# First stage of a decoder layer: one order of parts for each engine in place of one shared order

## The edit

Each engine gets a list of its own. Lists hold the same parts as before; some have a lag one larger (seg2, seg3, y1 to y3, gates, sumsq, softmax, prob_T, attended, res2), and GpSimd's norm_y and norm_b one smaller. GpSimd's list for the last iterations goes.

```diff
@@ -289,33 +289,36 @@
 
 
 
-        SCHEDULE = (
-            ("load_x", -1), ("load_ctx", 0), ("load_w1", 1), ("dt", 0),
-            ("conv0", 0), ("gate_T1", 1), ("silu0", 0), ("xbc0", 0), ("gate_T_out", 1),
-            ("conv1", 0), ("norm1", 2), ("mixed", 1), ("silu1", 0), ("xbc1", 0), ("res1", 1),
-            ("x2_T", 2), ("x2_T_out", 2), ("w2_high", 2), ("w2_low", 2), ("conv2", 0), ("silu2", 0), ("row_high", 2), ("xbc2", 0),
-            ("logits", 2), ("conv3", 0), ("split_x", -1), ("top", 2), ("silu3", 0), ("k", 1), ("norm0", 1),
-            ("k_out", 1), ("xbc3", 0), ("z0", 0), ("z_tanh0", 0), ("chosen", 2), ("z_gate0", 0),
-            ("v", 1), ("z1", 0), ("z_tanh1", 0), ("z_gate1", 0), ("seg0", 0), ("decay0", 0), ("seg1", 0),
-            ("decay1", 0), ("ranks", 2), ("top_exp", 2), ("v_out", 1), ("turn_x", 0), ("xdt", 0), ("slots", 2),
-            ("weight", 2), ("x1_T", 1), ("x1_T_out", 1), ("cb", 0), ("cb_masked", 0),
-            ("q", 1), ("q_out", 1), ("seg2", 0), ("seg3", 0), ("mix0", 0), ("y0", 0), ("mix1", 0), ("y1", 0),
-            ("w1_high", 1), ("positions", 2), ("decay2", 0), ("mix2", 0), ("scores", 1), ("decay3", 0),
-            ("neg_max", 1), ("softmax", 1), ("y2", 0), ("mix3", 0), ("gate0", 0), ("w1_low", 1), ("load_w2", 1),
-            ("y3", 0), ("prob_T", 1), ("prob_T_out", 1), ("gate_T0", 0), ("gate1", 0), ("sumsq", 0), ("attended", 1), ("res2", 1))
-        POOL_SCHEDULE = (
-            ("norm_y", 1), ("norm_b", 2), ("adt0", 0), ("send2", 3), ("norm_a", 1), ("split_x", -1), ("send3", 3),
-            ("adt1", 0), ("send0", 2), ("send1", 2))
-        POOL_TAIL = (
-            ("norm_y", 1), ("norm_b", 2), ("norm_a", 1), ("send2", 3), ("send3", 3), ("send0", 2), ("send1", 2))
+        LOADS = (
+            ("load_x", -1), ("load_ctx", 0), ("load_w1", 1), ("load_w2", 1))
+        PE_ORDER = (
+            ("seg2", 1), ("y1", 1), ("seg3", 1), ("y2", 1), ("prob_T", 2), ("y3", 1), ("attended", 2),
+            ("gate_T0", 1), ("gate_T1", 1), ("conv0", 0), ("mixed", 1), ("conv1", 0), ("conv2", 0),
+            ("x2_T", 2), ("conv3", 0), ("logits", 2), ("z0", 0), ("k", 1), ("v", 1), ("seg0", 0), ("z1", 0),
+            ("ranks", 2), ("x1_T", 1), ("cb", 0), ("q", 1), ("seg1", 0), ("turn_x", 0), ("scores", 1),
+            ("y0", 0))
+        ACT_ORDER = (
+            ("decay2", 1), ("softmax", 2), ("decay3", 1), ("prob_T_out", 2), ("sumsq", 1), ("gate_T_out", 1),
+            ("w2_high", 2), ("silu0", 0), ("silu1", 0), ("silu2", 0), ("split_x", -1), ("x2_T_out", 2),
+            ("row_high", 2), ("silu3", 0), ("z_tanh0", 0), ("k_out", 1), ("w1_high", 1), ("z_tanh1", 0),
+            ("x1_T_out", 1), ("decay0", 0), ("q_out", 1), ("top_exp", 2), ("decay1", 0))
+        DVE_ORDER = (
+            ("gate0", 1), ("w1_low", 2), ("gate1", 1), ("res2", 2), ("res1", 1), ("dt", 0), ("norm1", 2),
+            ("w2_low", 2), ("xbc0", 0), ("xbc1", 0), ("norm0", 1), ("xbc2", 0), ("top", 2), ("chosen", 2),
+            ("v_out", 1), ("xbc3", 0), ("slots", 2), ("z_gate0", 0), ("z_gate1", 0), ("cb_masked", 0),
+            ("positions", 2), ("mix0", 0), ("xdt", 0), ("neg_max", 1), ("mix1", 0), ("weight", 2), ("mix2", 0),
+            ("mix3", 0))
+        POOL_ORDER = (
+            ("adt0", 0), ("norm_a", 1), ("send2", 3), ("send3", 3), ("adt1", 0), ("split_x", -1), ("send0", 2),
+            ("norm_y", 0), ("norm_b", 1), ("send1", 2))
         FIRST_LOOPED = 3
 
-        def group_loop(eng, parts_of, schedule=SCHEDULE, tail=SCHEDULE):
-
-
-            def iteration(g, p, schedule=schedule):
-                for part, lag in schedule:
-                    if part not in parts_of or isinstance(g, int) and not 0 <= g - lag < GROUPS:
+        def group_loop(eng, parts_of, order):
+
+
+            def iteration(g, p):
+                for part, lag in order:
+                    if isinstance(g, int) and not 0 <= g - lag < GROUPS:
                         continue
                     parts_of[part](g - lag, (p - lag) % 2)
 
@@ -326,7 +329,7 @@
                 iteration(2 * i + 2, 0)
             iteration(GROUPS - 1, (GROUPS - 1) % 2)
             for g in range(GROUPS, GROUPS + 3):
-                iteration(g, g % 2, tail)
+                iteration(g, g % 2)
 
         def read_plan(plan, at, n, engine, max_val):
 
...
-            group_loop(sp, {"load_x": load_x, "load_w1": load_w(w1T, 0), "load_w2": load_w(w2T, 2), "load_ctx": load_ctx})
+            group_loop(sp, {"load_x": load_x, "load_w1": load_w(w1T, 0), "load_w2": load_w(w2T, 2), "load_ctx": load_ctx}, LOADS)
...
-                       POOL_SCHEDULE, POOL_TAIL)
+                              "norm_b": norm_b} | {f"send{t}": rows_of(t) for t in range(GT)}, POOL_ORDER)
...
```

More of the change, by code:

```diff
@@ L587, in _ @@
                               "adt1": lambda g, p: spread_adt(g, p, 1), "norm_y": norm_y, "norm_a": norm_a,
-                              "norm_b": norm_b} | {f"send{t}": rows_of(t) for t in range(GT)},
-                       POOL_SCHEDULE, POOL_TAIL)
+                              "norm_b": norm_b} | {f"send{t}": rows_of(t) for t in range(GT)}, POOL_ORDER)
             limit = pool.to_reg(TOPK * TOKENS - 1)
@@ L766, in _ @@
                        | {f"silu{c}": silu(c) for c in range(4)} | {f"z_tanh{h}": z_tanh(h) for h in range(2)}
-                       | {f"decay{t}": decays(t) for t in range(GT)})
+                       | {f"decay{t}": decays(t) for t in range(GT)}, ACT_ORDER)
             def gelus(j, b, ex):
@@ L1108, in _ @@
                        | {f"xbc{c}": silu(c) for c in range(4)} | {f"z_gate{h}": z_gates(h) for h in range(2)}
-                       | {f"mix{t}": mix(t) for t in range(GT)} | {f"gate{h}": gates(h) for h in range(2)})
+                       | {f"mix{t}": mix(t) for t in range(GT)} | {f"gate{h}": gates(h) for h in range(2)}, DVE_ORDER)
             plan, n_plan = sem("plan"), [0]
@@ L1456, in _ @@
                        | {f"conv{c}": conv(c) for c in range(4)} | {f"z{h}": z_proj(h) for h in range(2)}
-                       | {f"seg{t}": segments(t) for t in range(GT)} | {f"y{t}": outputs(t) for t in range(GT)})
+                       | {f"seg{t}": segments(t) for t in range(GT)} | {f"y{t}": outputs(t) for t in range(GT)},
+                       PE_ORDER)
             pe.wait_ge(sem("carry"), GROUPS)
```

## The computation

```python
zxbcdt = einsum('bld,ed->ble', x, in_proj_w)              # z, xBC, dt
xBC = silu(conv1d(xBC, conv_w) + conv_b)                  # x_part, B_part, C_part
dt = softplus(dt + dt_bias)
state = state * exp(A * dt_t) + (x_t * dt_t) * B_t        # scan over 128 tokens, 4 heads
y = (state . C_t) + x_part * D
y = y * silu(z); y = y * rsqrt(mean(y * y) + EPS) * norm_w
x = layernorm(x + y @ out_proj_w.T)                       # x1
attn = softmax((x @ Wq + bq) @ (ctx @ Wk + bk).T) / sqrt(128)
x = layernorm(x + attn @ (ctx @ Wv + bv))                 # x2
logits = -|x - keys|^2 + x @ rw.T + rb; topv, topi = top_k(logits, 4)
fused = sum_k softmax(topv)_k * (gelu(x @ w1[topi_k] + b1) @ w2[topi_k] + b2)
x = layernorm(x + fused)
```

## The kernel as it stood

| | before |
|---|---|
| time, median of 3 (us) | 682.69 |
| profiled execution: time, span (us) | 683.18, 681.3 |
| mean granted TensorE clock, share of full speed | 0.906 |
| busy TensorE, VectorE, ScalarE, GpSimd (us) | 537.7, 466.2, 356.8, 407.1 |
| row sends of GpSimd, line 580 (us busy, count) | 131.0, 128 |

### Its profile

The page is one execution under the profiler, slowest core; times in us unless marked ns, Lnnn a source line. Parts: engine busy times, 40 slices in busy tenths (PEclk is TensorE's granted clock), DMA queues, the critical chain, the costliest instruction groups (busy, mean ns, idle before and its releaser), DMA issues.

```text
span 681.3 us, 17490 instructions
## 1 busy us (share of the span) xinstructions
PE 537.7 (79%) x5099; PEld 472.2 (69%) x5100; DVE 466.2 (68%) x1217; ACT 356.8 (52%) x802; POOL 407.1 (60%) x438
## 2 busy tenths in 40 slices
PE   3999999899999999953208999999999999992000
PEld 3878888777777787742107889889899899892000
DVE  1855687687878787873815787787787787782675
ACT  0445565465656565632206667667667667670133
POOL 5233245768686868667762665665565566664564
PEclk9999999899999999975557999999999999997555
DMA  7021122323232322222583322232232223222894
GB/s 259 16 56 57 48 72 75 96 81 100 77 105 73 105 68 82 64 74 78 114 123 75 83 79 65 79 87 71 72 89 72 80 74 85 81 63 65 232 279 136
DMA packets 82581, 62.83 MB, mean 92 GB/s; under 512 B 14506, under 2 KB 72498, under 8 KB 82417
## 3 DMA queue, kind: packets, MB, share of 16 engines
q1 hardware_dynamic: 62498, 39.68, 21.7%
q0 software_dynamic: 9280, 17.08, 8.1%
q10 hardware_dynamic: 10768, 5.66, 3.4%
HBM read 38.99 MB, written 25.46 MB: 95 GB/s over the span
## 4 chain that ended last, share of the span: by engine, by line
PE 53%; DVE 13%; POOL 13%; issue 12%; DMA 5%; ACT 2%; SPq 1%; POOLq 0%; ACTq 0%; DVEq 0%
POOL rows_dram L580 9%; PE bank L1257 8%; PE bank L1258 8%; PE bank L1259 8%; PE bank L1504 6%; PE bank L1503 6%; PE bank L1505 5%; DMA arena<-parts_dram 3%; PE bank L1477 3%; POOL rstd L551 2%; PE bank L1265 2%; PE bank L1507 1%; PE bank L1349 1%; DMA arena<-in_xT_dram 1%; DVE x L966 1%
## 5 line engine op out<-in xcount | busy, mean ns | idle before, releaser
L599 POOL DMA_INDIRECT parts_dram<-arena x160 | 159.5, 997 | 109.6 <-issue 60.5
L776 ACT ACTIVATE arena<-bank,b_s 128x256 f32<-128x256 f32 x320 | 132.5, 465 | 73.1 <-DVE arena L1171 61.6
L580 POOL DMA_INDIRECT rows_dram<-rows,pos x128 | 131.0, 1023 | 60.4 <-issue 35.3
L1503 PE MATMUL bank<-w,arena 128*128 x640 | 122.9, 220 | 1.8 <-DVE arena L1171 1.8
L1504 PE MATMUL bank<-w,arena 128*128 x640 | 122.2, 220 | 0.0
L1505 PE MATMUL bank<-w,arena 128*128 x640 | 121.7, 219 | 0.0
L1257 PE MATMUL bank<-arena,w_hi 128*128 128x256 f16 x320 | 88.3, 276 | 0.4
L1259 PE MATMUL bank<-arena,w_hi 128*128 128x256 f16 x320 | 88.1, 275 | 0.0
L1258 PE MATMUL bank<-arena,w_lo 128*128 128x256 f16 x320 | 88.1, 275 | 0.0
L1180 DVE TENSOR_TENSOR arena<-bank,arena 128x256 f32<-128x256 f32 x80 | 33.9, 424 | 59.6 <-PE bank L1505 59.6
L1503 PEld LDWEIGHTS bank<-w,arena 128*128 128x128 f16 x640 | 62.5, 98 | 6.9 <-issue 4.4
(11 more groups left out here) (223 smaller groups left out, 1322.9 us busy)
## 6 DMA issues: line engine op xcount, KB each, us to landing
arena<-rows_dram SPq DMA_DIRECT2D x80, 130.0 KB, 2.3
arena<-parts_dram SPq DMA_DIRECT2D x32, 256.0 KB, 5.0
w_stage<-in_w1T_dram SPq DMA_DIRECT2D x16, 256.0 KB, 3.8
w_stage<-in_w2T_dram SPq DMA_DIRECT2D x16, 256.0 KB, 3.0
parts_dram<-arena POOLq DMA_INDIRECT x160
arena<-in_xT_dram SPq DMA_DIRECT2D x4, 512.0 KB, 6.9
xT_g<-in_xT_dram SPq DMA_DIRECT2D x8, 256.0 KB, 3.8
arena<-in_x_dram SPq DMA_DIRECT2D x8, 256.0 KB, 3.0
```

The source lines that it names most:

```text
L580: pool.indirect_dma_start(rows_dram, bass.IndirectOffsetOnAxis(ap=pos[p][:, n:n + 1], axis=0), rows[p][:, t, k, :], None).then_inc(sem(f"r ...
L599: pool.indirect_dma_start(parts_dram, bass.IndirectOffsetOnAxis(ap=dst, axis=0), y_s[b % Y_RING][:, i, :], None, bounds_check=limit, oob_i ...
L776: act.activation(hid[p][:, f, :], hb[:, (f % 2) * STEP:(f % 2 + 1) * STEP], ACT.Gelu, bias=b1_s[:, bass.ds(ex, 1), f:f + 1].rearrange("p e ...
L1503: mm(ps, h[:, f, 1, rows_of_i], w2[:, 0, :], start=(f == 0), stop=False)
```

## Forecast, written ahead of the run

The prediction took TensorE to set the first stage's pace and GpSimd's sends to bound its end. From 682.7 us it took 5 us saved and 3 us of tail loss: 680.7 us, 8 times in 10 between 673 and 688.

## Measured

The edit cost 3.2% of the run time.

The changed kernel takes 703.22 us (median, 701.65 to 707.65), the kernel before 683.02 us beside it: a ratio of 1.0321, 95% interval 1.0285 to 1.0357, 20.2 us slower.

A forecast was written before the change was run, and what follows sets the result against it.

The forecast's parts named there:

- TensorE's wait for x2: First stage, x2's transposes waiting for VectorE's normalisation: 7.3 us in five waits, expected to vanish nearly whole, about 7 us.
- Some 2 us of new waits in the chain seg, decay, mix, y: First stage: y0 to y3 follow closely with few fillers, each needing VectorE's mix, decay3 behind softmax; some 2 us returned.
- the last norm_y, forecast 5 us earlier: First stage up to the last group's norm_y on GpSimd: about 7 us gained, some 2 us returned, 5 us saved.
- The strongest way to the other side: First stage: tighter chain gives TensorE new waits as large as those lost, and the tail keeps 5 us: about 688 us.
- its full 5 us: End of first stage on GpSimd: four more sends of 1.26 us behind the last norm_b, 5 us later with nothing back.
- A tail of 3 us: End of first stage on GpSimd: 28 sends instead of 24 behind norm_b, 5 us later, some back; 3 us of loss.
- the 2 us expected back: End of first stage: send1 of group 5 fills GpSimd's pause ahead of norm_a, cutting the tail's loss from 5 to 3 us.

## Afterwards

### Why the prediction was wrong

**The main cause.** In four iterations VectorE's cast of the row positions to whole numbers takes 4.07 us instead of 0.17 us. The new order of VectorE puts it ahead of mix0 and xdt, which make the inputs of TensorE's products y0. It comes there at the moment when GpSimd in its own new order runs adt1 (two selects) and split_x (one instruction on two tensors) without a gap, and it gets through only when they end. TensorE then idles 3.8 us ahead of y0 each time, 15.3 us in the four iterations. The end of the first stage's iterations, the last group's norm_y on GpSimd, comes 16.2 us later, and the tail of row sends behind it adds 4.7 us, in a span 20.8 us longer. The 16.2 us are not the wait alone: the change also saved TensorE other waits, and behind each of the four long waits its granted clock fell to 0.50 of full speed for some microseconds. Over three iterations that last 13.9 us longer it was idle 8.8 us more, and the same 629 matmuls kept it busy 5.1 us more, at a mean granted clock of 0.94 in place of 1.00.

Two runs show that the cast is the cause. With VectorE's part positions, which holds the cast, alone moved behind weight, the kernel took 688.0 us, 1.0053 of the kernel before. With the cast alone left out (the sum writes whole numbers) and all new orders kept, it took 686.1 us, 1.0024 (0.9995 to 1.0053), against 1.0321 for the whole change. A third run shows what sets the cast's length: with GpSimd's split_x moved behind a send, so that only the two selects are left in the unbroken run, the cast fell to 2.73 to 2.86 us. The kernel gained nothing by that (708.2 us), since other waits took the place of what was saved.

**TensorE's wait for x2 would vanish nearly whole, 7 us saved.** In the new order it fell from 7.3 to 2.7 us over the same 200 us. The mechanism was right and the size too large; the rest is again VectorE's normalisation, whose single instruction took 1079 ns on average against 698 ns before. Even with the cast left out the change brought no measured gain. There TensorE got new waits for mix1, 4.5 us from 140 to 300 us, because mix1 took 2.48 us instead of 0.68 beside GpSimd's run, and the longer tail stayed (68.2 us in that trace, from an execution of 692.6 us).

**Some 2 us of new waits in the chain seg, decay, mix, y.** This is the step that failed. The new waits were 16.1 us at y0, over the same 200 us, and they came from xdt behind the cast, not from mix or decay3. The prediction took every instruction's duration from the old order and asked only which semaphore it waits for. It did not ask what GpSimd would be doing beside it. Nor did its sum have a term for a lower clock behind such waits. So the last norm_y, forecast 5 us earlier, came 16.2 us later.

**The strongest way to the other side, 688 us.** Here the prediction had the tight chain seg, decay, mix, y give TensorE as many new waits as it loses, with ScalarE's decay3 behind softmax, and the tail keep its full 5 us. The chain fell as the cause: with decay3 ahead of softmax the kernel became slower still (713.3 us), with the cast still at 4.08 us, and the changed kernel's list of TensorE's waits has none for mix.

**A tail of 3 us, as 28 sends instead of 24 stand behind the last norm_b.** From the last norm_y to the last send it took 65.6 us instead of 61.0, so 4.7 us. The mechanism was right: from that norm_b to the last send it took 37.9 us instead of 32.5, and four sends of 1.26 us are 5.0. Of the 2 us expected back only 0.7 came. The pause of 3.7 us ahead of norm_a was filled with sends, but GpSimd paused elsewhere, among others 1.5 us for VectorE ahead of the last norm_b. With VectorE's positions moved behind weight the last norm_y starts at 293.53 us, 1.2 us behind the kernel before, and the second stage's first load at 361.36 instead of 356.78 us; what is left of the slowdown there lies mostly in this tail.

The hint was in the profile before. Groups of VectorE's instructions by form, 140 to 290 us of the kernel before (busy us, mean ns of one, then idle time ahead of them):

```profile
L966 DVE TENSOR_SCALAR x<-res,mv,rstd 128x128 f32<-128x128 f32 x16 | 10.2, 698 | 6.4 <-POOL rstd L551 6.4
...
L966 DVE TENSOR_SCALAR arena<-arena,mv,rstd 128x128 f32<-128x128 f32 x16 | 4.9, 382 | 0.0
L1080 DVE TENSOR_TENSOR carry<-carry,group_n 128x16 bf16<-128x16 bf16 x5 | 4.7, 947 | 0.0
```

The same line at the same shape takes 698 or 382 ns, and an addition of 16 numbers a partition takes 947 ns; one at 208.68 us ended at 209.64, when GpSimd's selects ended at 209.61. So the old order had these collisions as well, and the first of them was in the wait that the prediction wanted to remove. At 382 ns in place of 698 the four normalisations of a group would take 1.3 us less, an estimate from these two lines; TensorE waited for them 1.5 us a time (7.3 us in five waits).

### What to carry to other kernels

An order of parts on one engine also decides what runs beside what. Before moving VectorE's small parts ahead of work that TensorE waits for, look at what GpSimd does at that moment, and keep casts and products of two SBUF tensors off the path beside GpSimd's long runs, or write the result without them. A tiny instruction with a mean far above its size can be a wait that the profile books as busy time, as the 4.07 us of a cast that alone takes 0.17 us.

### What the runs showed of the hardware

- VectorE's instruction did not get in between GpSimd's instructions when these followed one another without a gap: the cast outlasted three of them (4.07 us), and with GpSimd's split_x moved away from behind the two selects it outlasted these two (2.85 us). The Trainium skill, "SBUF — State Buffer", section "Summary: rules for kernel authors", has the later one wait until the first finishes; here the wait went on through the run. One cast of the changed kernel, at 106.02 us, took 1.06 us and did end with the first of three. What tells these cases apart stays open.
- A row send alone did not hold the cast: at 296.76 us it took 0.17 us in the middle of a send (296.40 to 297.36 us). The cast at 218.82 us, though, was held from the last send before the selects on, 0.65 us ahead of their recorded start. Why stays open.
- After the idle time at y0 TensorE's granted clock was lower. In the changed kernel it was idle from 220.3 to 224.1 us, and from 224 to 230 us the granted clock was 0.50 of full speed, the lower of its two levels (1.2 and 2.4 GHz), against 1.00 from 214 to 220 and again from 232 to 238 us. A group of four passes at line 1351 took 0.95 us there against 0.56 us at full clock. With the cast left out, 213 to 223 us had a clock of 1.00, behind an idle time of 1.15 us; the same idle time ahead of 247.5 us was followed by 0.50 from 250 to 252 us. What tells these two apart stays open. In three iterations of the changed kernel the same number of matmuls kept TensorE busy for 102.65 us, at a mean clock of 0.94, against 97.50 us at 1.00 in the kernel before.
